# Token differences of layer 1: shifted copies by DMA in place of transposes, in a two-layer recurrent kernel

## The edit

`e_flip` and `dif_evict` go. Each normalised tile in `xnt` is copied one partition down into `dif` by DMAs that ScalarE's queue starts (`shift`): partitions 0 to 111 and 112 to 126 in two transfers, partition 127 to partition 0 of the next tile's `dif`; between chunks that row goes by way of a DRAM row. VectorE then subtracts in place (`token_diffs`), token-major, from `xnt` and the shifted copy. `eT` is still made by `diffs`, for the dot products. The two `xnt` buffers are now also held until their copies have landed and their tile has been subtracted. The transposes of tiles 0 and 1 stay behind the first projection group, those of tiles 2 and 3 come singly behind the second and third.

```diff
@@
+    row_d = dram("row", [1, D], BF16, "Internal")
...
+    sh = [q["sh0"], q["sh1"]]
+    cr = [q["cr0"], q["cr1"]]
@@ -406,17 +409,9 @@
                 e.wait_ge(q["gw_ev"], 4 * (c - 1) + j + 3)
             flip(j % 2, lambda b: xnt[j % 2][:, b * 128:(b + 1) * 128], "x1_tp")
 
-        def e_flip(c, j):
-            e.wait_ge(q["e_d"], 4 * c + j + 1)
-            if j >= 2:
-                e.wait_ge(q["dif_ev"], 4 * c + j - 1)
-            else:
-                e.wait_ge(q["x1_ev"], 4 * c + j + 3)
-            flip(j % 2, lambda b: eT[:, b, j * 128:(j + 1) * 128], "e_tp")
-
         def den(c):
             e.wait_ge(q["w_a"], c + 1)
-            e.wait_ge(q["dif_ev"], 4 * c + 4)
+            e.wait_ge(q["x1_ev"], 4 * c + 4)
             o = ps[:, 5, 0:NT]
             if c == 0:
                 e.matmul(o[:, 0:1], mfirst[:], w5[:, 1:2], start=True, stop=True)
@@ -429,7 +424,8 @@
 
         def dots(c, i):
             if i == 0:
-                e.wait_ge(q["dif_ev"], 4 * c + 4)
+                e.wait_ge(q["x1_ev"], 4 * c + 4)
+                e.wait_ge(q["e_d"], 4 * c + 4)
             elif i == 1:
                 e.wait_ge(q["den_d"], 2 * c + 1)
             else:
@@ -500,8 +496,6 @@
                 for j in range(NT):
                     x1_flip(c - 1, j)
                 f1(c - 1, 0, 0)
-                for j in range(NT):
-                    e_flip(c - 1, j)
                 f1(c - 1, 1, 2)
                 return
             e.wait_ge(q["x0_ev"], 4 * c + 4)
@@ -521,12 +515,11 @@
                                      start=(i == 0), stop=(i == DB - 1))
                     m.then_inc(q[done], 1)
                 if c > 0:
-                    if eb < 2:
-                        x1_flip(c - 1, 2 * eb)
-                        x1_flip(c - 1, 2 * eb + 1)
-                    elif eb < 4:
-                        e_flip(c - 1, 2 * eb - 4)
-                        e_flip(c - 1, 2 * eb - 3)
+                    if eb == 0:
+                        x1_flip(c - 1, 0)
+                        x1_flip(c - 1, 1)
+                    elif eb < 3:
+                        x1_flip(c - 1, eb + 1)
 
         def ug(c):
             if c == NCH:
@@ -660,6 +653,7 @@
                 e.wait_ge(q["g_tp"], 4)
             elif c > 1:
                 e.wait_ge(q["x1_tp"], 4 * (c - 2) + j + 3)
+                e.wait_ge(cr[j], 16 * 2 * (c - 1))
             e.wait_ge(q["r0_p"], 4 * c + j + 1)
             e.tensor_scalar(xnt[j % 2][:], xtile(c, j), mv0[:, j, 0:1], rstd0[:, j:j + 1],
                             ALU.subtract, ALU.mult).then_inc(q["ap0_d"], 1)
@@ -683,6 +677,10 @@
         def ln1_apply(c, j):
             if j >= 2:
                 e.wait_ge(q["x1_tp"], 4 * c + j - 1)
+                e.wait_ge(q["dif_d"], 4 * c + j - 1)
+                e.wait_ge(cr[j % 2], 16 * (2 * c + 1))
+            elif c + 1 == NCH:
+                e.wait_ge(cr[j], 16 * 2 * c)
             elif c + 1 < NCH:
                 e.wait_ge(q["x0_tp"], 4 * (c + 1) + j + 3)
             e.wait_ge(q["r1_p"], 4 * c + j + 1)
@@ -695,10 +693,17 @@
             e.tensor_tensor(eT[:, :, j * 128:(j + 1) * 128], xn1T[:, :, a:a + 128], xn1T[:, :, a - 1:a + 127],
                             ALU.subtract).then_inc(q["e_d"], 1)
 
-        def dif_evict(c, j):
+        def token_diffs(c, j):
+
             t = 4 * c + j
-            e.wait_ge(q["e_tp"], t + 1)
-            e.tensor_copy(dif[:, t % 5, :], pt[j % 2]).then_inc(q["dif_ev"], 1)
+            e.wait_ge(sh[j % 2], 32 * (2 * c + j // 2 + 1))
+            if j > 0:
+                e.wait_ge(cr[(j - 1) % 2], 16 * (2 * c + (j - 1) // 2 + 1))
+            elif c > 0:
+                e.wait_ge(q["row"], 16 * c)
+            else:
+                e.wait_ge(q["row0_d"], 1)
+            e.tensor_tensor(dif[:, t % 5, :], xnt[j % 2][:], dif[:, t % 5, :], ALU.subtract).then_inc(q["dif_d"], 1)
 
         def kv(c, eb):
             e.wait_ge(q["k_ev"], 8 * c + eb + 1)
@@ -778,37 +783,41 @@
                 L = c - 1
                 if L > 0:
                     e.tensor_copy(xn1T[:, :, XO - 1:XO], xn1T[:, :, XO + T - 1:XO + T]).then_inc(q["col_d"], 1)
+                else:
+                    e.memset(dif[0:1, 0, :], 0.0).then_inc(q["row0_d"], 1)
                 for j in range(3):
                     residual(L, 1, j)
                 ln1_apply(L, 0)
                 residual(L, 1, 3)
                 ln1_apply(L, 1)
             if c == NCH:
+                token_diffs(L, 0)
                 ln1_apply(L, 2)
+                token_diffs(L, 1)
                 ln1_apply(L, 3)
+                token_diffs(L, 2)
+                token_diffs(L, 3)
                 for j in range(NT):
                     diffs(L, j)
-                for j in range(NT):
-                    dif_evict(L, j)
                 return
             if c == 0:
                 for eb in range(DB):
                     kv(c, eb)
                 return
             kv(c, 0)
+            token_diffs(L, 0)
             ln1_apply(L, 2)
+            token_diffs(L, 1)
             ln1_apply(L, 3)
+            kv(c, 1)
             diffs(L, 0)
             diffs(L, 1)
-            kv(c, 1)
+            kv(c, 2)
+            token_diffs(L, 2)
+            token_diffs(L, 3)
             diffs(L, 2)
+            kv(c, 3)
             diffs(L, 3)
-            kv(c, 2)
-            dif_evict(L, 0)
-            dif_evict(L, 1)
-            kv(c, 3)
-            dif_evict(L, 2)
-            dif_evict(L, 3)
             for eb in range(4, DB):
                 kv(c, eb)
@@ -930,9 +939,29 @@
             a = XO + j * 128
             e.copy(xn1T[:, :, a:a + 128], _r(pt[j % 2], "p (i t) -> p i t", i=DB)).then_inc(q["x1_ev"], 1)
 
+        def shift(c, j):
+
+            t = 4 * c + j
+            if t >= 5:
+                e.wait_ge(q["num_mm"], t - 3)
+            if j == 0 and c > 0:
+                e.wait_ge(cr[1], 16 * 2 * c)
+                e.dma_start(out=dif[0:1, t % 5, :], in_=row_d).then_inc(q["row"], 16)
+            e.wait_ge(q["ap1_d"], t + 1)
+            e.dma_start(out=dif[1:113, t % 5, :], in_=xnt[j % 2][0:112, :]).then_inc(sh[j % 2], 16)
+            e.dma_start(out=dif[113:128, t % 5, :], in_=xnt[j % 2][112:127, :]).then_inc(sh[j % 2], 16)
+            if j < 3:
+                if t >= 4:
+                    e.wait_ge(q["num_mm"], t - 2)
+                e.dma_start(out=dif[0:1, (t + 1) % 5, :], in_=xnt[j % 2][127:128, :]).then_inc(cr[j % 2], 16)
+            elif c + 1 < NCH:
+                if c > 0:
+                    e.wait_ge(q["row"], 16 * c)
+                e.dma_start(out=row_d, in_=xnt[j % 2][127:128, :]).then_inc(cr[j % 2], 16)
+
         def square(c, j):
             t = 4 * c + j
-            e.wait_ge(q["dif_ev"], t + 1)
+            e.wait_ge(q["dif_d"], t + 1)
             if j == 0 and c > 0:
                 e.wait_ge(q["st_p"], c)
                 e.wait_ge(q["tg_d"], 4 * c)
@@ -981,6 +1010,7 @@
             L = c - 1
             if c == NCH:
                 for j in range(NT):
+                    shift(L, j)
                     x1_evict(L, j)
                 for j in range(NT):
                     square(L, j)
@@ -998,9 +1028,14 @@
                 e.activation(trs[:, eb, :], ps[:, KVR_BANKS[(3 * eb + 2) % 6], :], AF.Tanh, scale=0.5
                              ).then_inc(q["th_ev"], 1)
                 if c > 0:
-                    if eb < 2:
-                        x1_evict(L, 2 * eb)
-                        x1_evict(L, 2 * eb + 1)
+                    if eb == 0:
+                        shift(L, 0)
+                        shift(L, 1)
+                        x1_evict(L, 0)
+                        x1_evict(L, 1)
+                    elif eb < 3:
+                        shift(L, eb + 1)
+                        x1_evict(L, eb + 1)
                     elif 3 <= eb < 5:
                         square(L, 2 * eb - 6)
                         square(L, 2 * eb - 5)
```

More of the change, by code:

```diff
@@ L148, in build_fused @@
              "cl0", "cl1", "cl2", "cl3", "ld0", "ld1", "ld2", "ld3", "wb0", "wb1", "wb2", "wb3", "st0", "st1",
-             "x0_tp", "x1_tp", "e_tp", "k_mm", "v_mm", "r_mm", "gate_mm", "up_mm", "o_mm", "du_mm", "dn_mm",
+             "x0_tp", "x1_tp", "sh0", "sh1", "cr0", "cr1", "row", "k_mm", "v_mm", "r_mm", "gate_mm", "up_mm", "o_mm", "du_mm", "dn_mm",
              "den_mm", "dots_mm", "gw_mm", "num_mm", "f1_mm", "g_tp", "tot_mm",
@@ L153, in build_fused @@
              "dpre", "bs0_d", "bn0_d", "ap0_d", "t1_d", "x1_d", "bs1_d", "bn1_d", "ap1_d", "col_d", "kv_d",
-             "e_d", "dif_ev", "den_d", "mc_d", "rs_d", "mg_d", "gw_ev", "tg_d", "h_d", "scan_d", "wkv_d", "out_d",
+             "row0_d", "e_d", "dif_d", "den_d", "mc_d", "rs_d", "mg_d", "gw_ev", "tg_d", "h_d", "scan_d", "wkv_d", "out_d",
              "gnrm_d", "asum_d", "scl_d", "wp_d", "wl_d",
```

## The computation

```python
xn = layernorm(x)
k, v, r = xn @ Wk.T, xn @ Wv.T, sigmoid(xn @ Wr.T)
# state' = decay * state + k*v ; wkv = state + exp(time_first) * k*v
s = (r * wkv) @ Wo.T
g = silu((silu(xn @ wg.T) * (xn @ wu.T)) @ wd.T)
x = x + s * g
xn = layernorm(x)                              # layer 1
diffs = xn[:, 1:, :] - xn[:, :-1, :]           # token t minus token t-1
windows = the last 8 diffs of each token
mag = norm(windows); normed = windows / mag
combined = pos_weights * tanh(2 * mag)
g_weights = softmax(2 * cosine(normed, guidance))
blended = 0.6 * normed + 0.4 * g_weights @ guidance
s = (blended * combined).sum(window) / combined.sum(window)
g = silu(xn @ (ternary(weight) * scale).T)
x = x + s * g
```

## Where the time went without the edit

| | |
|---|---|
| time, median of 3 runs | 1884.94 us (1882.58 to 1885.58) |
| profiled execution, its own time | 1885.48 us |
| its span on the slowest core (core 7) | 1883.7 us |
| spans of all cores | 1868.7 to 1883.7 us |
| busy: TensorE, VectorE, ScalarE, GpSimd | 94%, 39%, 28%, 15% |
| share of TensorE in the chain that ended last | 83% |
| DMA queue of the hardware, of the software (16 engines' span) | 32.4%, 27.9% |
| VectorE: one subtraction into `eT`, 128x1024 | 697 ns (median of 32) |
| VectorE: one normalisation into `xnt`, 128x1024 | 0.81 us |

### Its profile

The page is one execution under the profiler, slowest core; times in us unless marked ns, Lnnn a source line. Parts: engine busy times, 40 slices in busy tenths (PEclk is TensorE's granted clock), DMA queues, the critical chain, the costliest instruction groups (busy, mean ns, idle before and its releaser), DMA issues.

```text
span 1883.7 us, 25776 instructions; the slowest of 8 cores (1868.7 to 1883.7 us)
## 1 busy us (share of the span) xinstructions
PE 1775.0 (94%) x8894; PEld 826.5 (44%) x8894; DVE 727.5 (39%) x1247; ACT 522.0 (28%) x775; POOL 281.5 (15%) x623
## 2 busy tenths in 40 slices
PE   5939999999999989999999999999999999999976
PEld 2414444444444444444444444444444444444432
DVE  2227443432444223442425334343244434353233
ACT  2313223321332223322242322332233222323123
POOL 2101221121210202012200011001020011000022
PEclk9969999999999999999999999999999999999988
DMA  7978899998989986656543443343443443434401
GB/s 152 195 151 150 148 167 157 195 181 145 184 192 228 202 186 181 167 160 203 149 162 116 154 161 127 137 157 134 160 138 129 150 163 129 155 108 134 146 1 45
DMA packets 48222, 287.18 MB, mean 152 GB/s; under 512 B 5728, under 2 KB 6112, under 8 KB 25056
## 3 DMA queue, kind: packets, MB, share of 16 engines
q1 hardware_dynamic: 35856, 203.71, 32.4%
q0 software_dynamic: 12096, 81.79, 27.9%
q10 hardware_dynamic: 144, 0.03, 0.0%
HBM read 323.26 MB, written 44.04 MB: 195 GB/s over the span
## 4 chain that ended last, share of the span: by engine, by line
PE 83%; DMA 9%; DVE 3%; issue 2%; POOL 2%; ACT 0%; POOLq 0%; DVEq 0%; SPq 0%; ACTq 0%
PE ps L567 34%; PE ps L520 15%; PE ps L629 14%; PE ps L457 6%; PE ps L614 4%; DMA ring<-w_d 4%; PE ps L494 3%; PE ps L438 3%; DMA dif<-wlT 2%; PE ps L384 2%; DMA xb<-x 1%; DMA ring<-w_gu 1%; PE ps L489 1%; PE ps L485 1%; DMA xa<-x 1%
## 5 line engine op out<-in xcount | busy, mean ns | idle before, releaser
L567 PE MATMUL ps<-xn0T,ring 128*128 128x512 bf16 x3072 | 686.9, 380 | 32.6 <-ACT sgt L1034 27.8
L567 PEld LDWEIGHTS ps<-xn0T,ring 128*128 128x128 bf16 x3072 | 299.5, 98 | 390.5 <-issue 38.7
L629 PE MATMUL ps<-ring,h 128*128 128x512 bf16 x1536 | 337.0, 379 | 9.1 <-DMA ring<-w_d 9.1
L520 PE MATMUL ps<-xn0T,ring 128*128 128x512 bf16 x1536 | 342.6, 383 | 1.4 <-ACT xn0T L923 1.4
L831 DVE TENSOR_TENSOR h<-ps,sgt 128x512 bf16<-128x512 f32 x192 | 132.6, 690 | 493.0 <-PE ps L567 374.6
L1034 ACT ACTIVATE sgt<-ps 128x512 bf16<-128x512 f32 x192 | 114.7, 597 | 463.1 <-PE ps L567 462.8
L629 PEld LDWEIGHTS ps<-ring,h 128*128 128x128 bf16 x1536 | 149.0, 98 | 186.7 <-issue 11.6
L520 PEld LDWEIGHTS ps<-xn0T,ring 128*128 128x128 bf16 x1536 | 150.4, 99 | 179.9 <-issue 8.5
L457 PE MATMUL ps<-wl_tern,xn1T 128*128 128x512 bf16 x512 | 117.0, 382 | 0.0
L673 DVE TENSOR_TENSOR t<-kvs,g 128x512 bf16<-128x512 bf16 x64 | 26.8, 419 | 230.2 <-ACT g L972 230.1
L614 PE MATMUL ps<-ring,trs 128*128 128x512 bf16 x512 | 113.1, 379 | 1.5 <-DMA ring<-w_o 1.5
(11 more groups left out here) (132 smaller groups left out, 1293.8 us busy)
## 6 DMA issues: line engine op xcount, KB each, us to landing
ring<-b_gu SPq DMA_DIRECT2D x60, 1024.0 KB, 4.9
ring<-w_gu POOLq DMA_DIRECT2D x36, 1024.0 KB, 15.3
ring<-b_kvr SPq DMA_DIRECT2D x40, 768.0 KB, 4.3
ring<-b_d SPq DMA_DIRECT2D x28, 1024.0 KB, 4.9
ring<-w_d POOLq DMA_DIRECT2D x20, 1024.0 KB, 16.1
ring<-w_kvr POOLq DMA_DIRECT2D x24, 768.0 KB, 11.5
out<-tg SPq DMA_DIRECT2D x32, 512.0 KB, 7.5
b_gu<-ring SPq DMA_DIRECT2D x12, 1024.0 KB, 13.7
```

Of the source, the lines that this page charges most:

```text
L520: m = e.matmul(ps[:, KVR_BANKS[n % 6], :], wv[:, k, i, :], xn0T[:, i, :], start=(i == 0), stop=(i == DB - 1))
L567: m = e.matmul(ps[:, (2 * hb + k) % 4, :], wv[:, hb % 2, k, i, :], xn0T[:, i, :], start=(i == 0), stop=(i == DB - 1))
L629: m = e.matmul(ps[:, j, :], h_sb[:, 8 * v + b, j * 128:(j + 1) * 128], wv[:, b, :], start=(v == 0 and b == 0), stop=(v == 2 and b == 7))
```

## Timing with the edit

Change in run time: -0.27%.

The changed kernel takes 1880.38 us (median of 9 runs; before 1884.35 us in the same 9 rounds): ratio 0.9973, 95% interval 0.9961 to 0.9985. In some executions, four of these nine, one die shows a lower granted clock and takes longer; times of a kernel given here are medians over all its executions, while ratios leave those out (the five others here lie between 1877.62 and 1880.38 us). The profiled execution took 1880.34 us, with a span of 1878.8 us on its slowest core (core 3). So the kernel is faster, by some 5 us (0.27%) where 14 were forecast.

What follows compares the result with a forecast made beforehand. TensorE was taken to bound the projection stage, with only the inserted transposes separating its matmul groups. The sum -12 (transposes) - 4 (tail) + 2 (weight waits), about -14 us, gave 1871 us, range 1863 to 1883.

Steps and rivals of the forecast that it cites:

- The price of the transposes: Projection stage: two pairs of transposed tiles removed in each of seven chunks, 0.74 to 1.06 us each, 10 to 15 us.
- The tail: After the last transposed tile: with shifted copies the squares start earlier, without the 4.71 us wait; 3 to 4 us saved.
- a landing of up to 5 us costs nothing: Projection stage: copies issued from 1155.2, third tile's transpose due at 1161.7, about 1.5 us of VectorE work between; no cost.
- the 5 us of room: Projection stage: time a copy may take to land before the third tile's transpose is held up; up to 5 us.
- the path by way of the third tile's transposes: Projection stage: copy landing, then about 1.5 us of subtraction and normalisation, then the third tile's transpose, due at 1161.7.
- The way to a slower kernel that was named: First three layer 1 chunks: copies queue behind weight transfers, land in 11.5 us, cost 20 us; kernel near 1889 us; slower 0.09.
- The 2 us allowed for weights that come too late: First chunks, while weights are converted: TensorE sometimes waits for weights, so 2 us or so of the savings are lost.

## Looking back

### Why the prediction was right on the price and wrong on the waits

The main cause of the small gain: the change puts VectorE, which works in order, behind DMA copies whose landing takes some 5 to 10 us while weights are loaded, and what stands behind those waits (two normalisations and a product) is what TensorE needs next. With copies of the same size issued at the same places but of a constant tile and with nobody waiting for them, the kernel took 1866.58 us (ratio 0.9890 to the kernel before, against 0.9973 for the change); with the third and fourth tile in buffers of their own and the late subtractions and squares behind the products, the full computation took 1862.17 us (0.9891).

- **The price of the transposes (10 to 15 us on TensorE's path) was right.** Where nobody waits for a copy, the projection stages of chunks 1 to 7 take 318.0 us together (mean of 8 cores) against 330.4 before: 12.4 us, or 0.89 us for each of the 14 pairs, between the 0.74 and 1.06 reckoned; with the full computation and both waits out of the way they take 318.7. As the change was made they take 333.1, so this gain was there and was given back.
- **The tail (3 to 4 us) was right in its mechanism and a little small:** the stage from chunk 7's output projection to the end fell from 120.3 to 114.8 us, 5.5 us. TensorE's wait for the window weights fell by 3.0 us (4.2 to 1.2, mean of 8 cores), as forecast; the transposes that also went there, 2.6 us in the timeline, the prediction had left out. In the tail nothing else is being loaded and a copy lands in 2.4 to 2.5 us. This is the gain that was measured.
- **The failed step: "a landing of up to 5 us costs nothing; 768 KB on the hardware queue land in 4.3 us, and a copy is smaller".** The sum put the waits for the copies at nothing; they cost 15.1 us of projection stages (333.1 against the 318.0 where nobody waits). On the slowest core a copy of 224 KB took 4.8 us to land in chunk 5 and 7.5 in chunk 1, one of 30 KB 4.9 and 9.6. A tile also needs both pieces, and ScalarE issues them one after the other (0.57 us, then 0.86), so that in chunk 5 from the first issue at 1157.70 to the subtraction at 1163.41 5.7 us passed. There the 5 us of room were reckoned nearly right, and were overrun by less than a microsecond: the third tile's transposes wait mostly 0.5 to 1.1 us in chunks 4 to 7, and up to 3.9 us in chunks 2 and 3, where weights are still converted. The wait comes from the two buffers of normalised tiles, which are held until their copies have landed; buffers of their own for the third and fourth tile take the stage from 45.65 to 44.55 us in chunks 4 to 7.
- **What the prediction didn't see: a second thing behind the same waits.** It followed only the path by way of the third tile's transposes. The waits for the third and fourth copy also stood ahead of the fourth product k*v; in chunk 1 TensorE stalled for it by 1.70 to 4.90 us on every core, and on the slowest core the granted clock was 0.56 of 2.4 GHz in the 6.3 us after the stall (mostly the lower level, 1.2 GHz), against 1.00 before, so that 17 matmuls ran where the rate of the 10 us behind them (49 matmuls) gives 31. With that product moved ahead of the waits, and ScalarE's squares of the two late tiles with it, chunk 1 fell from 52.1 to 47.4 us. The Trainium skill ("TensorE: Matmul & The Clock Gate", Part 1) says that a gate lowers TensorE's clock by how busy the engine has lately been; this trace agrees (0.56 after 3.46 us of stall).
- **The way to a slower kernel that was named (copies that land late beside the converting weight transfers, 20 us lost in the first three chunks) did take place,** at about half its price: chunks 1 to 3 take 150.5 us, against 139.9 where nobody waits, and in chunk 1 by way of the product and not of the third tile.
- **The 2 us allowed for weights that come too late were not seen:** TensorE's waits for weights, nearly all in the gate and up stage of chunk 0 and the output stages of chunks 0 to 2, took 8.4 us before and 6.7 after (mean of 8 cores), and those output stages 176.5 and 176.3 us.

That the copies' own load is not the cause is shown: without any copies the kernel took 1867.17 us, with copies and no waits 1866.58, each to within some 3 us, and the projection stages of chunks 1 to 7 took 319.0 and 318.0. What makes a copy land later beside other transfers was not isolated. The Trainium skill ("DMA: Bandwidth & Descriptors", "Issuing engines are not separate DMA queues") says that transfers started from different engines end up on the same 16 DMA engines and interleave there; the landings are in line with that and do not prove it: 2.5 us for 224 KB when nothing else is under way, 4.8 beside the weight loads of chunk 5, 7.5 beside the converting loads of chunk 1 (slowest core).

### What to carry to other kernels

Before a transpose or another on-chip step is traded for a DMA, list everything that stands behind the wait for its landing in the consuming engine's order, and what TensorE needs of it; then put that work ahead of the wait or give it buffers that the DMA doesn't hold. Size the landing from transfers that run at the same time in that stage, not from a row of larger transfers elsewhere: a smaller copy does not land sooner in proportion. A gain in a stage where nothing else is loaded (here the tail) says little about the same trade in a loaded one.

### What the runs showed of the hardware

- The landing of a copy within SBUF hardly depended on its size: 30 KB and 224 KB both took 2.4 to 2.5 us in the tail and 4.8 to 4.9 in chunk 5; the row of 2 KB took 1.7 and 4.1.
- Issuing from ScalarE's queue was not free, and not in proportion to size: 0.57 us for 112 partitions, 0.86 for 15, 0.54 for one in the first tile of chunk 5, some 2 us a tile. ScalarE computed nothing for 4.28 us while it issued the copies of that chunk's first two tiles. The Trainium skill ("DMA: Bandwidth & Descriptors", "Issuing engines are not separate DMA queues") calls the time to start a transfer usually small beside the transfer; in the tail one start took a fifth to a third of the unloaded landing (0.52 of 2.5 us for 224 KB, 0.84 of 2.4 for 30 KB). It cost the kernel nothing measurable: 1867.17 us without any copies, 1866.58 with copies that nobody waits for.
